# Mamba states on one Trainium2 core: 24 of the 64 products with C on POOL, chosen by unit

## The chip, the cores and the metric

The kernel runs on one core of one Trainium2 chip. A core has TensorE (PE: matmuls, into PSUM), VectorE (DVE), ScalarE (ACT), GpSimd (POOL) and SyncE (SP, which here only issues transfers). They run side by side and wait for one another on semaphores. The metric is the time of one execution in microseconds (us) on the device; lower is better.

## The reference

Two layers run over x of 128 sequences x 64 tokens x 256 features: an attention layer (16 heads of 16 features) and then a Mamba layer with 512 inner channels and 16 states. The change touches the states alone:

```python
def step(h, inp):
    dt_t, B_t, C_t, u_t = inp
    dA = jnp.exp(dt_t[:, :, None] * A)
    h = h * dA + (dt_t * u_t)[:, :, None] * B_t[:, None, :]
    y = jnp.einsum('bdn,bn->bd', h, C_t)
    return (h, y)
...
_, ys = jax.lax.scan(step, h0, seq)
y = jnp.transpose(ys, (1, 0, 2)) + u * D_param
y = y * jax.nn.silu(z)
```

So each of the 16 states of each channel is decayed, fed, multiplied with C and summed over the states.

## The kernel before

**Tiles and units.** A tile is 8 sequences, 512 tokens; there are 16 tiles. The states of one tile are worked through in 64 units of 128 partitions x 512 tokens: 4 chunks of 128 channels (`IC`), in each 4 groups of 4 states (`NG`), in each 4 quarters of 32 channels (`QD`). Unit k is chunk k // 16, group k // 4 % 4, quarter k % 4. Four units with the same chunk and group make a quad, n = k // 4.

**One unit.** ScalarE makes the decay da(k) = exp(...) into one of two PSUM banks (`decay`, L621; it waits for scan k-2). POOL makes bu(k) = (dt u) * B into a ring of 4 tiles in SBUF (`times_b`, L446; it waits for scan k-4). VectorE scans, hp(k) = scan(da(k), bu(k)), into a ring of 8 tiles in SBUF (`scan_unit`, L884). Then hp(k) is multiplied in place with C: on VectorE (`times_c`, L893), where it stands behind the next scan, or on POOL (`times_c` of POOL, L455), where it stands behind bu(k+4). When a quad has its four products, TensorE sums the states into a PSUM bank (`sum_states`, L1127). The scan of unit k waits until quad k // 4 - 2 is summed.

**What runs beside it.** While tile i is scanned, the same engines do the Mamba front part of tile i+1 ("middle": `conv` L857, `silu_u` L866, `step_size` L877 and others), the attention of tile i+2 and the first norm and projections of tile i+3 ("ahead"). Each engine has one hand-written order: the tuples at the head of the file say behind which unit each piece is issued, as `SHIFT_AT` for the scores on VectorE, `CONV_AT` and `SILU_AT` for the convolution and its gate (units 27 to 34), `BEHIND` for TensorE by quad. TensorE's products go through a ring of three PSUM banks (`front`). The last tiles have less beside the scan: tile 13 has no "ahead", tile 14 no attention, tile 15 only the scan.

**Which engine reads what.** The scan and the convolution take one input from PSUM and one from SBUF. L893 takes both inputs from SBUF (hp, c_rep), as do L866 (u2, pre) and L802, a tiny instruction that makes the shift of a norm. All of POOL's instructions read two tiles of SBUF.

**Which products POOL takes.** `POOL_C` lists quads: of each listed quad POOL takes the first unit. 12 quads are listed: units 0, 4, 8, 12, 16, 28, 36, 40, 44, 48, 52 and 60 of each tile.

Of the kernel before, what the change touches and what calls it, by code (L numbers as in the profile page):

```python
# [14 lines left out]
ALU = mybir.AluOpType  # L15
# [13 lines left out]
DC, IC, CC = D // P, DI // P, CE // P  # L29
# [3 lines left out]
NG = NS // SG  # L33
QD = P // SD
UNITS = IC * NG * QD
# [40 lines left out]
}  # L76

POOL_C = (0, 1, 2, 3, 4, 7, 9, 10, 11, 12, 13, 15)

# [52 lines left out]
def build(nc, d, out):  # L132
# [4 lines left out]
    with ExitStack() as ctx:  # L137
        def sb(name, *shape):
            return ctx.enter_context(nc.sbuf_tensor(name, list(shape), F32))[(slice(None),) * len(shape)]
# [4 lines left out]
        def sem(name):  # L144
            return ctx.enter_context(nc.semaphore(name))
# [38 lines left out]
        b_rep, c_rep = sb("b_rep", P, NG, TOK), sb("c_rep", P, NG, TOK)  # L184
# [41 lines left out]
        scanned, ch_ready, pool_ch, quad_summed = sem("scanned"), sem("ch_ready"), sem("pool_ch"), sem("quad_summed")  # L226
# [11 lines left out]
        def y_taken_before_out(i):  # L238

            return i * 3 + 4 if not isinstance(i, int) or i < TILES - 2 else 2 * TILES + i  # L240

        def pool_c(k):

            return sum(n * QD < k for n in POOL_C)

        def vec_c(k):

            return k - pool_c(k)
# [11 lines left out]
        def run(loop, body, first_hook=None, second_hook=None):  # L260

            scan, middle, attention, ahead = KINDS
            start = Work((ahead,), False, None, True, 0)
            body(-3, start)
            if first_hook:
                first_hook()
            work = Work((attention, ahead), False, start)
            body(-2, work)
            if second_hook:
                second_hook()  # L270
            work = Work((middle, attention, ahead), False, work)
            body(-1, work)
            work = Work((scan, middle, attention, ahead), False, work)
            body(0, work)
            front_per = len(work.front.at) // len(front)
            with loop(1, TILES - 3) as i:
                last = Work(work.kinds, True, None, False, i * front_per + (work.front.before - front_per))
                body(i, Work(work.kinds, True, last))
            n = TILES - 4
            work = Work(work.kinds, True, None, False, n * front_per + work.front.before)  # L280
            work = Work((scan, middle, attention), True, work)
            body(TILES - 3, work)
            work = Work((scan, middle), True, work)
            body(TILES - 2, work)
            work = Work((scan,), True, work)
            body(TILES - 1, work)
            body(TILES, Work((), True, work))
# [139 lines left out]
        @block.gpsimd  # L427
        def _(pool):
            pool.wait_ge(later_loaded, LATER_LOADS)

            def add_out_b(tile, s):

                if s == 0:
                    pool.wait_ge(res_loaded, tile * 16 + 16)
                nc.gpsimd.tensor_tensor(xt[:, s], xt[:, s], out_b_all[:], ALU.add).then_inc(xb_ready, 1)  # L435

            def times_b(i, before, products, k):

                c, g, q = k // (NG * QD), k // QD % NG, k % QD
                if g == 0 and q == 0:  # L440
                    pool.wait_ge(rep_ready[c % 2], i * 256 + (c // 2 + 1) * 128)
                if c == 0 and q == 0:
                    (before if g < 2 else products).taken(pool, f"B{g}")
                if k >= BU_RING or not isinstance(i, int) or i > 0:
                    pool.wait_ge(scanned, i * UNITS + (k + 1 - BU_RING))
                nc.gpsimd.tensor_tensor(bu[:, k % BU_RING], rep4[:, c % 2, 1, q], b_rep[:, g], ALU.mult).then_inc(bu_ready, 1)  # L446

            def times_c(i, before, products, n):

                k = n * QD  # L450
                if n < NG:
                    (before if n < 2 else products).taken(pool, f"C{n}")
                pool.wait_ge(scanned, i * UNITS + (k + 1))
                slot = hp[:, k % HP_RING]
                nc.gpsimd.tensor_tensor(slot, slot, c_rep[:, n % NG], ALU.mult).then_inc(pool_ch, 1)  # L455

            def times_step(j, products, m):

                products.taken(pool, f"DT{m}")
                pool.wait_ge(u_ready, j * IC + (m + 1))  # L460
                nc.gpsimd.tensor_tensor(stage[:, m % 2, 1], stage[:, m % 2, 0], u2[:, m], ALU.mult).then_inc(dtu_ready, 1)  # L461

            def add_x1(tile, s, out_before):

                pool.wait_ge(x1_loaded, tile * 16 + 16)
                pool.wait_ge(y_emptied[s], out_before + 1)
                part = gate[:, 2 * s:2 * s + 2]
                nc.gpsimd.tensor_tensor(part, part, x1_keep[:, 2 * s:2 * s + 2], ALU.add).then_inc(out_ready, 1)  # L468

            def body(i, work):  # L470
                for k in range(UNITS):
                    if work.scan:
                        times_b(i, work.last.front, work.front, k)
                        if k >= QD and k % QD == 0 and k // QD - 1 in POOL_C:
                            times_c(i, work.last.front, work.front, k // QD - 1)
                    if work.middle and k in DTU_AT:
                        times_step(i + 1, work.front, DTU_AT.index(k))
                    if work.tail and k in OUT_ADD_AT:
                        add_x1(i - 1, OUT_ADD_AT.index(k), y_taken_before_out(i))
                    if work.attention and k in ADD_AT:  # L480
                        add_out_b(i + 2, ADD_AT.index(k))
                if work.scan and IC * NG - 1 in POOL_C:
                    times_c(i, work.last.front, work.front, IC * NG - 1)

            run(pool.Fori, body)

        @block.scalar
        def _(act):
# [117 lines left out]
            def take_c(i, products, g):  # L606
                products.ready(act, f"C{g}")
                if not isinstance(i, int) or i > 0:
                    act.wait_ge(ch_ready, i * VEC_C - (VEC_C - vec_c(UNITS - NG * QD + QD * (g + 1))))
                    act.wait_ge(pool_ch, i * len(POOL_C) - (len(POOL_C) - pool_c(UNITS - NG * QD + QD * (g + 1))))  # L610
                nc.scalar.copy(c_rep[:, g], products.bank(f"C{g}")).then_inc(products.taken_sem(f"C{g}"), 1)
# [111 lines left out]
        def _(vec):  # L723
# [160 lines left out]
                v.tensor_tensor_scan(hp[:, k % HP_RING], da[k % 2][:], bu[:, k % BU_RING], 0.0, ALU.mult, ALU.add).then_inc(scanned, 1)  # L884

            def times_c(i, before, products, k):
                if k % QD == 0 and k // QD in POOL_C:
                    return
                if k < NG * QD and k % QD < 2:
                    (before if k < 2 * QD else products).taken(vec, f"C{k // QD}")  # L890
                vec.wait_ge(scanned, i * UNITS + (k + 1))
                slot = hp[:, k % HP_RING]
                v.tensor_tensor(slot, slot, c_rep[:, k // QD % NG], ALU.mult).then_inc(ch_ready, 1)  # L893
# [89 lines left out]
        def _(pe):  # L983
# [137 lines left out]
            def sum_states(i, n):  # L1121

                pe.wait_ge(ch_ready, i * VEC_C + vec_c(n * QD + QD))
                if n in POOL_C:
                    pe.wait_ge(pool_ch, i * len(POOL_C) + pool_c(n * QD + QD))
                for q in range(QD):
                    ins = t.matmul(acc[SD * q:SD * q + SD], sel_red[:], hp[:, (n * QD + q) % HP_RING], start=False, stop=(n % NG == NG - 1),  # L1127
                                   tile_position=(0, SD * q), skip_group_check=True)
                ins.then_inc(quad_summed, 1)
# [149 lines left out]
```

## Time and profile before

| what | us |
|---|---|
| median of 3 runs (2865.97 to 2875.47) | 2872.18 |
| the profiled execution | 2870.36 |
| its span, first to last instruction | 2868.6 |
| VectorE busy | 2540.1 (89%) |
| POOL busy | 2022.7 (71%) |
| PE busy | 2024.0 (71%) |
| ScalarE busy | 1630.9 (57%) |

The profile is of one execution. Busy time of an engine is the time in which one of its instructions runs, also where the instruction stands still inside, waiting for a port. "Idle before" is the time for which an engine had nothing to run, with the instruction whose end released it. Start times are from the span's start; two instructions that overlap a little are pipelined, so what one adds to its engine is the distance of starts, not its duration.

### The profile page before, as it was taken

The numbers are of one execution on the slowest core, as the hardware profiler recorded it, in microseconds if no ns is written. First come the engines' busy times: TensorE is split into PE (matmuls) and PEld (weight loads), VectorE is DVE, ScalarE is ACT, GpSimd is POOL, SyncE is SP. The second block draws the span as 40 slices with busy tenths as digits, with TensorE's granted clock in tenths as the row PEclk, the third lists the DMA queues.
The fourth block names the chain that finished last, engine by engine and source line by source line (L and its number), as shares of the span: only waits on it lengthen the run. The fifth ranks groups of instructions, "written<-read, shape, count | busy, mean of one in ns | idle before, by whom it ended". The sixth has DMA issues, their size and how long they took to land.

```text
span 2868.6 us, 38258 instructions
## 1 busy us (share of the span) xinstructions
PE 2024.0 (71%) x10696; PEld 939.6 (33%) x10696; DVE 2540.1 (89%) x3453; ACT 1630.9 (57%) x2901; POOL 2022.7 (71%) x1380
## 2 busy tenths in 40 slices
PE   5787686777768778676777778677676867766454
PEld 3543242332423334232333424234242333422111
DVE  1439999999899999999999999999999999999997
ACT  2456565655656466565646656565565656556542
POOL 0017785968768587776859778596876859688897
PEclk9788788888878778887878878778897877878765
DMA  3132224333323432323343232433242343323340
GB/s 119 32 95 61 63 63 97 96 82 79 87 54 81 96 96 67 95 66 74 81 96 93 69 75 54 91 96 90 75 93 54 71 96 88 82 74 89 88 105 13
DMA packets 166905, 227.86 MB, mean 79 GB/s; under 512 B 31089, under 2 KB 83217, under 8 KB 166738
## 3 DMA queue, kind: packets, MB, share of 16 engines
q1 hardware_dynamic: 163186, 222.43, 32.5%
q10 hardware_dynamic: 3552, 3.84, 0.4%
q14 instruction: 140, 1.15, 0.2%
q8 instruction: 27, 0.44, 0.1%
HBM read 175.24 MB, written 50.99 MB: 79 GB/s over the span
## 4 chain that ended last, share of the span: by engine, by line
POOL 38%; issue 33%; DVE 15%; PE 7%; ACT 5%; DMA 1%; POOLq 1%; DVEq 0%; SPq 0%; ACTq 0%
POOL bu L446 31%; DVE hp L884 6%; POOL hp L455 4%; DVE hp L893 3%; POOL xt L435 2%; POOL gate L468 1%; PE front L1018 1%; ACT da L621 1%; PE front L1050 1%; PE front L1046 1%; DVE pre L857 1%; DVE stats L793 1%; ACT z L512 1%; POOL stage L461 1%; PE front L1112 1%
## 5 line engine op out<-in xcount | busy, mean ns | idle before, releaser
L446 POOL TENSOR_TENSOR bu<-rep,b_rep 128x512 f32<-128x512 f32 x1024 | 1571.8, 1544 | 637.9 <-DVE hp L884 606.5
L884 DVE TENSOR_TENSOR_SCAN hp<-da,bu 128x512 f32<-128x512 f32 x1024 | 1235.0, 1211 | 145.1 <-ACT da L621 120.7
L621 ACT ACTIVATE da<-rep,a_col 128x504 f32<-128x504 f32 x1024 | 698.6, 685 | 493.6 <-DVE hp L884 472.1
L893 DVE TENSOR_TENSOR hp<-hp,c_rep 128x512 f32<-128x512 f32 x832 | 649.5, 782 | 0.0
L1127 PE MATMUL acc<-hp,sel_red 128*32 128x512 f32 x2048 | 367.1, 797 | 367.4 <-DVE hp L893 367.2
L1018 PE MATMUL front<-xm,w_in 128*128 128x512 f32 x512 | 305.3, 729 | 45.6 <-ACT stage L524 26.6
L455 POOL TENSOR_TENSOR hp<-hp,c_rep 128x512 f32<-128x512 f32 x192 | 255.4, 1330 | 0.0
L1127 PEld LDWEIGHTS acc<-hp,sel_red 128*32 128x32 f32 x2048 | 45.5, 122 | 558.1 <-DVE hp L893 305.9
L461 POOL TENSOR_TENSOR stage<-stage,u 128x512 f32<-128x512 f32 x64 | 102.6, 1603 | 155.0 <-DVE stage L877 155.0
L1012 PE MATMUL front<-ident,z 128*128 128x128 f32 x256 | 64.0, 416 | 170.6 <-ACT z L512 89.0
L1018 PEld LDWEIGHTS front<-xm,w_in 128*128 128x128 f32 x512 | 106.4, 230 | 213.8 <-issue 117.4
L1112 PE MATMUL front<-xd,sel_bc 96*128 96x512 f32 x256 | 158.2, 744 | 13.7 <-DVE prob L824 12.5
L1058 PE MATMUL front<-ident,prob 128*128 128x128 f32 x512 | 91.4, 307 | 100.5 <-DVE stage L877 98.3
L1046 PE MATMUL front<-mask_bias,sel_b 128*128 128x512 f32 x256 | 160.2, 712 | 2.9 <-DVE da L777 2.0
L530 ACT ACTIVATE prob<-prob 128x512 f32<-128x512 f32 x128 | 80.4, 628 | 130.3 <-DVE prob L824 130.3
L1050 PEld LDWEIGHTS front<-kk,qh 32*64 32x64 f32 x2048 | 116.4, 139 | 114.5 <-issue 114.5
L857 DVE SCALAR_TENSOR_TENSOR pre<-front,conv_w,pre 128x504 f32<-128x504 f32 (+2 forms) x192 | 140.5, 732 | 12.9 <-ACT pre L568 8.4
L1050 PE MATMUL front<-kk,qh 32*64 32x128 f32 x2048 | 148.7, 286 | 0.0
L821 DVE TENSOR_REDUCE smax<-front 128x8 f32<-128x512 f32 x128 | 87.3, 682 | 43.9 <-PE front L1050 43.9
L536 ACT COPY probT<-front 128x512 f32<-128x512 f32 x128 | 74.0, 578 | 89.1 <-PE front L1058 89.1
L1100 PE MATMUL front<-u,w_xp 128*96 128x512 f32 x128 | 95.4, 871 | 38.5 <-DVE u L866 38.5
L1058 PEld LDWEIGHTS front<-ident,prob 128*128 128x128 f32 x512 | 64.8, 156 | 164.3 <-issue 157.7
(113 smaller groups left out, 2954.9 us busy)
## 6 DMA issues: line engine op xcount, KB each, us to landing
rep<-staged SPq DMA_DIRECT2D x512, 256.0 KB, 6.2
staged<-stage SPq DMA_DIRECT2D x64, 512.0 KB, 3.9
xz<-in_x SPq DMA_DIRECT2D x16, 512.0 KB
xt<-in_x SPq DMA_DIRECT2D x16, 512.0 KB, 6.3
gate<-gate_rows SPq DMA_DIRECT2D x32, 256.0 KB, 3.9
x_rows<-xt SPq DMA_DIRECT2D x16, 512.0 KB, 4.8
x_keep<-x_rows SPq DMA_DIRECT2D x16, 512.0 KB, 4.6
out_x<-gate SPq DMA_DIRECT2D x16, 512.0 KB, 3.2
```

The lines of the kernel that those rows point to most:

```text
L446: nc.gpsimd.tensor_tensor(bu[:, k % BU_RING], rep4[:, c % 2, 1, q], b_rep[:, g], ALU.mult).then_inc(bu_ready, 1)
L455: nc.gpsimd.tensor_tensor(slot, slot, c_rep[:, n % NG], ALU.mult).then_inc(pool_ch, 1)
L621: nc.scalar.activation(seqs(da[k % 2][:])[:, :, 1:T], seqs(rep4[:, c % 2, 0, q])[:, :, 1:T], ACT.Exp, scale=a_col[:, u:u + 1]).then_inc(da ...
L857: ins = v.scalar_tensor_tensor(out=acc_u[:, :, sft:T], in0=x_u[:, :, 0:T - sft], scalar=conv_w[:, m, TAPS - 1 - sft:TAPS - sft], in1=acc_u ...
L884: v.tensor_tensor_scan(hp[:, k % HP_RING], da[k % 2][:], bu[:, k % BU_RING], 0.0, ALU.mult, ALU.add).then_inc(scanned, 1)
L893: v.tensor_tensor(slot, slot, c_rep[:, k // QD % NG], ALU.mult).then_inc(ch_ready, 1)
L1018: ins = t.matmul(products.bank(name)[:], w[:, c], rhs[:, c], start=(c == 0), stop=(c == DC - 1))
L1046: t.matmul(bnk[:].rearrange("p (s o m) -> p s o m", s=SUB, o=2), sel_b2[:], bias, start=True, stop=False, skip_group_check=True)
L1050: ins = t.matmul(bnk[T * b2:T * b2 + T, s * P:s * P + P], qh[rows, m, b * T:b * T + T], kk[rows, m, b].rearrange("p o m -> p (o m)"), star ...
L1058: ins = t.transpose(products.bank(f"T{pr}")[:, s * P:s * P + P], prob[:, pr % 2, s * P:s * P + P], ident[:])
L1112: t.matmul(products.bank(name)[:], sel_bc[:, g], xd[0:R + 2 * NS], start=True, stop=True).then_inc(group_ready, 1)
L1127: ins = t.matmul(acc[SD * q:SD * q + SD], sel_red[:], hp[:, (n * QD + q) % HP_RING], start=False, stop=(n % NG == NG - 1), tile_position=( ...
```

## The change

`POOL_C` lists units in place of quads, 24 of the 64 of each tile, and POOL and VectorE look a unit up in it. Twelve units of each tile move from VectorE to POOL: 1, 17, 18, 20, 21, 24, 25, 29, 30, 32, 33 and 34. The old twelve stay where they are. TensorE waits for POOL's count in each quad that has a product there. VectorE now waits for `c_rep` in each of the first 16 units that it multiplies, where it waited in the first two of each quad. On POOL a product with C still stands directly behind bu(k+4); a loop after the last unit takes what is listed of units 60 to 63.

```diff
--- before.py
+++ after.py
@@ -75,7 +75,7 @@
     14: ("B1", "C0", "C1"),
 }
 
-POOL_C = (0, 1, 2, 3, 4, 7, 9, 10, 11, 12, 13, 15)
+POOL_C = (0, 1, 4, 8, 12, 16, 17, 18, 20, 21, 24, 25, 28, 29, 30, 32, 33, 34, 36, 40, 44, 48, 52, 60)
 
 
 
@@ -241,7 +241,7 @@
 
         def pool_c(k):
 
-            return sum(n * QD < k for n in POOL_C)
+            return sum(n < k for n in POOL_C)
 
         def vec_c(k):
 
@@ -445,14 +445,13 @@
                     pool.wait_ge(scanned, i * UNITS + (k + 1 - BU_RING))
                 nc.gpsimd.tensor_tensor(bu[:, k % BU_RING], rep4[:, c % 2, 1, q], b_rep[:, g], ALU.mult).then_inc(bu_ready, 1)
 
-            def times_c(i, before, products, n):
-
-                k = n * QD
-                if n < NG:
-                    (before if n < 2 else products).taken(pool, f"C{n}")
+            def times_c(i, before, products, k):
+
+                if k < NG * QD:
+                    (before if k < 2 * QD else products).taken(pool, f"C{k // QD}")
                 pool.wait_ge(scanned, i * UNITS + (k + 1))
                 slot = hp[:, k % HP_RING]
-                nc.gpsimd.tensor_tensor(slot, slot, c_rep[:, n % NG], ALU.mult).then_inc(pool_ch, 1)
+                nc.gpsimd.tensor_tensor(slot, slot, c_rep[:, k // QD % NG], ALU.mult).then_inc(pool_ch, 1)
 
             def times_step(j, products, m):
 
@@ -471,16 +470,18 @@
                 for k in range(UNITS):
                     if work.scan:
                         times_b(i, work.last.front, work.front, k)
-                        if k >= QD and k % QD == 0 and k // QD - 1 in POOL_C:
-                            times_c(i, work.last.front, work.front, k // QD - 1)
+                        if k - QD in POOL_C:
+                            times_c(i, work.last.front, work.front, k - QD)
                     if work.middle and k in DTU_AT:
                         times_step(i + 1, work.front, DTU_AT.index(k))
                     if work.tail and k in OUT_ADD_AT:
                         add_x1(i - 1, OUT_ADD_AT.index(k), y_taken_before_out(i))
                     if work.attention and k in ADD_AT:
                         add_out_b(i + 2, ADD_AT.index(k))
-                if work.scan and IC * NG - 1 in POOL_C:
-                    times_c(i, work.last.front, work.front, IC * NG - 1)
+                if work.scan:
+                    for k in range(UNITS - QD, UNITS):
+                        if k in POOL_C:
+                            times_c(i, work.last.front, work.front, k)
 
             run(pool.Fori, body)
 
@@ -884,9 +885,9 @@
                 v.tensor_tensor_scan(hp[:, k % HP_RING], da[k % 2][:], bu[:, k % BU_RING], 0.0, ALU.mult, ALU.add).then_inc(scanned, 1)
 
             def times_c(i, before, products, k):
-                if k % QD == 0 and k // QD in POOL_C:
+                if k in POOL_C:
                     return
-                if k < NG * QD and k % QD < 2:
+                if k < NG * QD:
                     (before if k < 2 * QD else products).taken(vec, f"C{k // QD}")
                 vec.wait_ge(scanned, i * UNITS + (k + 1))
                 slot = hp[:, k % HP_RING]
@@ -1121,7 +1122,7 @@
             def sum_states(i, n):
 
                 pe.wait_ge(ch_ready, i * VEC_C + vec_c(n * QD + QD))
-                if n in POOL_C:
+                if pool_c(n * QD + QD) > pool_c(n * QD):
                     pe.wait_ge(pool_ch, i * len(POOL_C) + pool_c(n * QD + QD))
                 for q in range(QD):
                     ins = t.matmul(acc[SD * q:SD * q + SD], sel_red[:], hp[:, (n * QD + q) % HP_RING], start=False, stop=(n % NG == NG - 1),
```

## Rows read from the trace of the kernel before

**Rows 1.** Waits of VectorE, whole run: us in total, times, longest us

```profile
DVE hp L884 <- ACT da L621: 120.7, 99, 2.6
...
DVE hp L884 <- POOL bu L446: 13.0, 3, 10.5
```

**Rows 2.** Busy time by window: units 0-15, 16-35, 36-63 of tile 7; 16-35 of 14, 15

```profile
core 0: us, PE busy (x) PEld busy (x) DVE busy (x) ACT busy (x) POOL busy (x), PEclk, DMA share, GB/s
1401.30:1440.70 39.40, 29.50 (x136) 15.96 (x133) 34.86 (x47) 26.46 (x53) 29.22 (x21) 0.91 0.19 40
1440.70:1506.30 65.60, 46.31 (x284) 21.00 (x282) 62.44 (x97) 33.53 (x65) 35.99 (x24) 0.77 0.46 105
1506.30:1571.40 65.10, 49.02 (x251) 20.35 (x250) 60.74 (x72) 41.38 (x66) 61.10 (x43) 0.81 0.30 81
2620.20:2673.90 53.70, 26.67 (x76) 8.49 (x76) 52.29 (x71) 27.89 (x53) 37.39 (x25) 0.75 0.51 118
2759.90:2799.90 40.00, 12.95 (x44) 1.96 (x44) 38.69 (x43) 13.94 (x21) 38.88 (x26) 0.54 0.64 144
```

**Rows 3.** Groups by line, units 16-35 of tile 7: count | busy us, mean ns | idle

```profile
L893 DVE TENSOR_TENSOR hp<-hp,c_rep 128x512 f32<-128x512 f32 x19 | 12.7, 666 | 0.0
...
L446 POOL TENSOR_TENSOR bu<-rep,b_rep 128x512 f32<-128x512 f32 x21 | 33.9, 1614 | 30.2 <-DVE hp L884 29.8
```

**Rows 4.** VectorE in order of time, tile 7: start us, us, instruction [idle <-releaser]

```profile
1408.90 0.63 DVE L802 SCALAR_TENSOR_TENSOR shift<-mv,rstd 128x4 f32<-128x4 f32 x1
...
1447.19 0.14 DVE L802 SCALAR_TENSOR_TENSOR shift<-mv,rstd 128x4 f32<-128x4 f32 x1
...
1449.79 0.67 DVE L893 TENSOR_TENSOR hp<-hp,c_rep 128x512 f32<-128x512 f32 x1
...
1450.37 0.68 DVE L898 TENSOR_TENSOR yz<-zs,acc 128x512 f32<-128x512 f32 x1
...
1458.96 1.39 DVE L815 TENSOR_TENSOR vv<-front,v_mask 64x512 f32<-64x512 f32 x2
...
1468.40 1.23 DVE L884 TENSOR_TENSOR_SCAN hp<-da,bu 128x512 f32<-128x512 f32 x1 [0.95 <-ACT da L621]
...
1480.77 0.67 DVE L866 SCALAR_TENSOR_TENSOR u<-u,pre 128x512 f32<-128x512 f32 x1
...
1481.35 1.22 DVE L802 SCALAR_TENSOR_TENSOR shift<-mv,rstd 128x4 f32<-128x4 f32 x1
...
1483.82 1.23 DVE L884 TENSOR_TENSOR_SCAN hp<-da,bu 128x512 f32<-128x512 f32 x1 [1.24 <-ACT da L621]
...
1485.54 1.75 DVE L866 SCALAR_TENSOR_TENSOR u<-u,pre 128x512 f32<-128x512 f32 x1
...
1498.10 1.75 DVE L866 SCALAR_TENSOR_TENSOR u<-u,pre 128x512 f32<-128x512 f32 x1
...
1502.09 1.15 DVE L866 SCALAR_TENSOR_TENSOR u<-u,pre 128x512 f32<-128x512 f32 x1
...
1517.22 1.22 DVE L884 TENSOR_TENSOR_SCAN hp<-da,bu 128x512 f32<-128x512 f32 x1 [2.60 <-ACT da L621]
```

**Rows 5.** POOL in order of time, units 28-30 of tile 7

```profile
1478.64 1.26 POOL L455 TENSOR_TENSOR hp<-hp,c_rep 128x512 f32<-128x512 f32 x1
...
1480.93 1.63 POOL L446 TENSOR_TENSOR bu<-rep,b_rep 128x512 f32<-128x512 f32 x1 [1.03 <-DVE hp L884]
...
1485.12 1.62 POOL L446 TENSOR_TENSOR bu<-rep,b_rep 128x512 f32<-128x512 f32 x1 [2.56 <-DVE hp L884]
```

**Rows 6.** TensorE in order of time, tile 7

```profile
1460.40 1.11 PE L1012 MATMUL front<-ident,z 128*128 128x128 f32 x4 [1.82 <-DVE vv L815]
...
1503.30 1.93 PE L1100 MATMUL front<-u,w_xp 128*96 128x512 f32 x2 [2.25 <-DVE u L866]
```

**Rows 7.** ScalarE in order of time, tile 7, before unit 25

```profile
1466.77 0.59 ACT L536 COPY probT<-front 128x512 f32<-128x512 f32 x1 [1.61 <-PE front L1058]
```

**Rows 8.** POOL in order of time, units 18-27 of tile 15

```profile
2769.84 16.73 POOL L446 TENSOR_TENSOR bu<-rep,b_rep 128x512 f32<-128x512 f32 x10
```

## The prediction

> **What bounds the kernel now.** I read the waits of VectorE first. In the whole run its scan waited 120.7 us for the decay of ScalarE and only 13.0 us for POOL's bu, 10.5 of it in one wait [rows 1]: VectorE, busy 89%, sets the pace, with a few meeting points with ScalarE, and POOL is not on the path. Next the windows [rows 2]. A tile in the middle of the run takes 39.4 + 65.6 + 65.1 = 170.1 us. In the middle stretch, units 16 to 35, VectorE is busy 62.4 of 65.6 us and POOL only 36.0; in the last stretch POOL is busy 61.1 of 65.1. Eleven of the twelve moved products lie in the middle stretch, one (unit 1) in the first, none in the last. So the question is what VectorE's time is worth in units 16 to 35, and what POOL's additional work there disturbs.
>
> **What one product costs.** On VectorE the step from the start of an L893 to the next instruction is 1450.37 - 1449.79 = 0.58 us [rows 4]; its 19 instructions in the stretch average 666 ns [rows 3], so none is held up there. On POOL one takes 1.26 us [rows 5]. Eleven more are 13.9 us, and POOL idles 30.2 us in the stretch, nearly all of it waiting for a scan [rows 3]. There is room on POOL.
>
> **What the two engines do to each other.** An L866 that starts as a scan ends takes 0.67 us, and the bu that POOL begins 0.16 us later takes 1.63 [rows 4, 5]. Where a kept L893 stands between scan and L866, POOL's bu starts at 1485.12, ahead of the L866 of 1485.54, and that takes 1.75 [rows 4, 5]: it stood still until the bu ended at 1485.12 + 1.62 = 1486.74. A 4-element L802 takes 0.14 us with POOL idle and 1.22 behind a bu [rows 4]. So a VectorE instruction with two SBUF inputs and a POOL instruction exclude each other, the first one wins, and the second adds its own time after it. The Trainium skill, "SBUF — State Buffer", Who interferes with whom, says just this of two-input VectorE instructions against GpSimd reads; these rows agree. Two things follow. A moved product can hold up those that stay on VectorE (seven L893 in the stretch), by 0 to 1.26 us each. But a moved L893 also leaves the first place after its scan to the L866 behind it, which then takes 0.67 in place of 1.75.
>
> **The sum over a tile, in VectorE's order.** The durations are those above; where POOL is at a given moment I followed, with 1.26 us for each POOL instruction and exclusion as above, and those values are estimates.
> - Unit 1: 0.58 less. Behind it stands L802, already held by POOL (0.63 against 0.14 us [rows 4]), and it stays held a little longer since POOL's next bu keeps its place. I keep 0.35; ends 0 and 0.58.
> - Units 17, 18, 20: 3 x 0.58 = 1.74 up to the second L815 of unit 21 [rows 4]. POOL now does C(17), an L468 and C(18) in a row, so bu(23) comes late and the kept product 19 meets it: about 0.75 lost (ends 0 and 1.26). Left: 1.0.
> - Unit 21: nothing. The transposes that follow L815 on TensorE start at 1460.40, released by it [rows 6]; behind them come sums and more transposes, a copy by ScalarE that waited for TensorE [rows 7], and the decay for which scan 25 waits 0.95 us at 1468.40 [rows 4]. This chain of TensorE and ScalarE moves as a whole with L815, so what VectorE saves between L815 and scan 25 only lengthens its wait.
> - Units 24, 25: 1.16 less, but POOL then has C(24), bu(29) and C(25) in one piece and the kept product 26 stands about 0.9 (ends 0 and 1.26). Left: 0.25, in all 1.25 at the convolutions of units 27 and 28. Scan 30's wait of 1.24 us for ScalarE [rows 4] stays: its chain begins at L802 in unit 29, which is in VectorE's own order and comes 1.25 earlier.
> - Unit 29: 0.58, and the L866 behind it becomes first after scan 30: 1.75 - 0.67 = 1.08 more [rows 4]. Unit 30: 0.58. Unit 32: 0.58, and again 1.08 at the L866 of 1498.10 [rows 4]. Unit 33: 0.58; the last L866 (1.15 us now [rows 4]) meets C(33) and becomes about 1.4, -0.25. Sum 4.2.
> - Unit 34: nothing. The last L866 releases TensorE's last x_dbl product at 1503.30 [rows 6], and from there TensorE and ScalarE lead to scan 40, which waits 2.60 us [rows 4]. That chain moves with L866; product 34 lies behind it.
>
> Sum: 0.35 + 1.25 + 4.2 = 5.8 us of 170.1. The other edits cost nothing: the semaphore waits that VectorE adds in units 0 to 15 are for copies long made by ScalarE, and TensorE's sum of a quad still waits last for the quad's fourth unit, which is VectorE's in every quad and comes after POOL's; if POOL fell two units behind the scan, that cover would be gone and the next front products would come late. No transfer and no queue is moved. In units 36 to 63, where POOL is full, nothing is changed, and POOL enters them as before since it is tied to the scan by its ring of 4.
>
> **The last tiles.** Tile 13 has the same L866s but no norm in unit 29: about 5.5 us. Tile 14: units 16 to 35 take 53.7 us with POOL busy 37.4 [rows 2]; the additional 13.9 us nearly fill it, and the time before scan 25 hangs on TensorE and ScalarE, so I take 4. Tile 15 has only the scan: 40.0 us with POOL busy 38.9 [rows 2], and ten units there step with POOL, 16.73 us for ten bu, 1.67 each [rows 8], which is 1.26 for bu and 0.41 in which L893 has the port. A moved product adds 1.26 and gives back 0.41: 11 x 0.85 = 9.4, less 1.1 us of POOL idle: 8 us slower.
>
> **Sum and forecast.** 13 x 5.8 + 5.5 + 4 - 8 = 77 us. The profiled execution, 2870.4 with 1.8 us outside its span, becomes 2793; it lies 1.8 us below the median of the runs, so I forecast 2795, 2.7% faster.
>
> **Rivals.**
> - *The kept instructions pay.* If all seven kept L893 of the stretch and the L802 of unit 17 meet POOL half-way (0.63 us each, 5.0 us) in place of the 1.65 counted above, and the two L866 gain nothing because POOL is late by the 1 us that separates them (-2.2), a tile gains 5.8 - 3.4 - 2.2 = 0.2 to 2.4; with 2 us the run is 2872 - 13 x 2 - 5 (tiles 13 and 14) + 8 = 2849. For it: POOL goes from 36 to nearly 46 us of busy time in a stretch of 60. Against it: POOL may run four units ahead of the scan and in this stretch waited for the scan before nearly each bu [rows 3], so it has as much to lose before it is late.
> - *All of it comes through.* If TensorE and ScalarE are not as stiff as I read them (units 21 and 34 count) and the kept products meet nothing, a tile gains 12 x 0.58 + 2 x 1.08 = 9.1: 2872 - 14 x 9.1 - 5 (tile 14) + 8 = 2748.
> - *The port becomes the bound: slower.* Each move makes the port busier by 0.85 us. In units 16 to 35 it is taken for 35 x 1.26 + 7 x 0.41 + 4 x 0.4 = 49 us after the change. It decides where VectorE and ScalarE alone would need less than that; with 60 us in the full tiles it does so only if the kept two-input instructions each wait out a whole POOL instruction: 11 x 1.26 = 13.9 lost, less the 2.6 that the L866s lose already, against 6.4 won: 4.9 us slower per tile, about 2872 + 14 x 4.9 + 8 = 2949. Tile 15 shows it, the full tiles have 10 us of room. The Trainium skill, "Perfetto Trace Analysis", Optimizing Scalar/DVE Operations, warns that moving work between these two engines might not help since they share a port; by that the outcome would be this rival or the first.
> - *The change hardly does what it says.* If POOL's product were late for the quad's sum, TensorE would give its wait from VectorE to POOL and the scan its wait to TensorE: time within 0.3% of before. The four units between product and need speak against it.
>
> **How the numbers follow.** Forecast with its neighbourhood (gain of 4 to 7.5 us per full tile) 0.62; kept instructions pay 0.16; all comes through 0.11; port bound 0.06; no effect 0.05. I call 0.3% (8.6 us) the least that a measurement of this kernel can tell from no change. The first rival lies mostly above that bound: faster 0.87, same 0.07, slower 0.06. For the range I take the high end at a gain of 2.3 us per full tile, 2845, and the low end close to the second rival, 2750.
>
> **What the profile after would show.** Right: in units 16 to 35 of a full tile 60 us in place of 65.6, the first and third blocked L866 at 0.67, the seven kept L893 at some 0.9 on average with the long ones at 19 and 26, scan 25 and scan 40 with longer waits for ScalarE than 0.95 and 2.60, POOL idle 13 us in the stretch, the other two stretches at 39 and 65, tile 15 some 8 us longer. Wrong: L866 still at 1.75 (POOL late), scans that wait for POOL's bu in full tiles, or TensorE's sums that wait for L455 with VectorE waiting for front products.

## The result and the profile after

The changed kernel takes 2769.85 us (median of 4 runs, 2766.75 to 2770.88) against 2870.43 us of the kernel before in runs beside it: a ratio of 0.9647, interval 0.9628 to 0.9666, 3.5% faster. The forecast of 2795 us lay 25 us above that.

The profiled execution took 2766.75 us with a span of 2765.0. The page of the changed kernel, its first part (busy us, share of the span, instructions):

```profile
PE 2008.1 (73%) x10696; PEld 932.4 (34%) x10696; DVE 2423.1 (88%) x3261; ACT 1630.5 (59%) x2901; POOL 2203.1 (80%) x1572
```

VectorE has 117 us less to do and POOL 180 more; VectorE still sets the pace. Its waits in the changed kernel (us in total, times, longest) show the same meeting points as before [rows 1]:

```profile
DVE hp L885 <- ACT da L622: 128.9, 107, 2.3
...
DVE hp L885 <- POOL bu L446: 21.6, 9, 10.5
```

The scan waits 8.2 us more for ScalarE and 8.6 us more for POOL. The waits put down to POOL are the 10.5 at the very first scan, as before, one of 1.23 in tile 15, and seven of 1.15 to 1.61 at the first scan of a full tile. There the scan waited 1.05 to 1.82 before too, mostly put down to TensorE or ScalarE: over tiles 1 to 12 these first scans wait 15.6 us in place of 14.0, 1.6 more in all. Busy time by window in the changed kernel, the stretches of [rows 2] (units 0-15, 16-35 and 36-63 of tile 7, then units 16-35 of tiles 14 and 15; us, PE, PEld, DVE, ACT and POOL busy with counts, PEclk, DMA share, GB/s):

```profile
1343.60:1383.60 40.00, 33.63 (x136) 18.03 (x133) 34.65 (x47) 25.65 (x51) 30.10 (x22) 0.81 0.19 39
1383.60:1441.70 58.10, 44.57 (x293) 20.78 (x293) 54.69 (x85) 32.88 (x64) 46.43 (x34) 0.82 0.50 118
1441.70:1506.70 65.00, 47.88 (x246) 19.21 (x242) 60.85 (x72) 41.28 (x66) 61.26 (x43) 0.82 0.32 82
2511.30:2561.10 49.80, 27.29 (x75) 8.36 (x76) 46.91 (x59) 27.40 (x52) 46.56 (x34) 0.73 0.56 127
2649.20:2691.80 42.60, 12.66 (x43) 2.13 (x44) 32.88 (x31) 13.27 (x20) 42.60 (x33) 0.50 0.61 133
```

Units 16 to 35 of tile 7 fell from 65.6 to 58.1 us, where 60 was forecast; the stretches beside them hardly moved (39.4 to 40.0 and 65.1 to 65.0). In tile 14 the stretch lost 3.9 us. In tile 15 it grew, and POOL is busy for all of its 42.60 us. The groups of units 16 to 35 of tile 7, after:

```profile
L894 DVE TENSOR_TENSOR hp<-hp,c_rep 128x512 f32<-128x512 f32 x8 | 6.4, 796 | 0.0
...
L446 POOL TENSOR_TENSOR bu<-rep,b_rep 128x512 f32<-128x512 f32 x20 | 29.4, 1478 | 12.5 <-DVE hp L885 12.4
...
L454 POOL TENSOR_TENSOR hp<-hp,c_rep 128x512 f32<-128x512 f32 x13 | 16.9, 1300 | 0.0
```

The kept products average 796 ns against 666 in [rows 3]: they are held up, though not by much. POOL's idle time fell from 30.2 to 12.5 us. VectorE of the changed kernel in order of time, tile 7 (start us, us, instruction, [idle <-releaser]), beside [rows 4]:

```profile
1348.19 0.69 DVE L822 TENSOR_REDUCE smax<-front 128x8 f32<-128x512 f32 x1 [0.52 <-PE front L1051]
...
1351.23 0.87 DVE L803 SCALAR_TENSOR_TENSOR shift<-mv,rstd 128x4 f32<-128x4 f32 x1
...
1396.90 1.29 DVE L894 TENSOR_TENSOR hp<-hp,c_rep 128x512 f32<-128x512 f32 x1
...
1404.51 1.22 DVE L885 TENSOR_TENSOR_SCAN hp<-da,bu 128x512 f32<-128x512 f32 x1 [1.23 <-ACT da L622]
...
1413.02 0.86 DVE L894 TENSOR_TENSOR hp<-hp,c_rep 128x512 f32<-128x512 f32 x1
...
1421.23 0.67 DVE L867 SCALAR_TENSOR_TENSOR u<-u,pre 128x512 f32<-128x512 f32 x1
...
1424.27 1.22 DVE L885 TENSOR_TENSOR_SCAN hp<-da,bu 128x512 f32<-128x512 f32 x1 [1.24 <-ACT da L622]
1425.41 0.67 DVE L867 SCALAR_TENSOR_TENSOR u<-u,pre 128x512 f32<-128x512 f32 x1
...
1435.70 0.67 DVE L867 SCALAR_TENSOR_TENSOR u<-u,pre 128x512 f32<-128x512 f32 x1
...
1437.99 1.27 DVE L867 SCALAR_TENSOR_TENSOR u<-u,pre 128x512 f32<-128x512 f32 x1
...
1452.12 1.22 DVE L885 TENSOR_TENSOR_SCAN hp<-da,bu 128x512 f32<-128x512 f32 x1 [2.26 <-ACT da L622]
```

Two gates that took 1.75 us take 0.67, and the last one 1.27. The kept product 19 waits out the rest of a POOL instruction (1.29), product 26 waits less (0.86). Scan 30 waits 1.24 us as before. Scan 40 waits 2.26 and not longer than its 2.60, and the 1.23 at 1404.51 is a new wait, at scan 23. The first two rows are from units 0 to 3; they come up at unit 1 below.

**Where the time went.** The starts of the scans in the two traces divide the 103.6 us between the spans of the profiled executions. From the first scan to the end of the last it is 2633.1 us before and 2538.1 after, 95.0 less: 92.8 gained in the 13 full tiles, 0 to 12 (7.1 each), 7.3 in tile 13 and 3.1 in tile 14, and 8.1 lost in tile 15 (119.0 to 127.1 us). The first scan started at 207.7 us and not 216.1; that is no effect of the change, since executions of one and the same kernel start it near 208 or near 216. TensorE's granted clock goes with it: between 183 and 203 us it is 1.00 in the five profiled executions, of all the runs here, that start by 209.6 us, and 0.57 to 0.62 in the eight that start at 214.7 or later. When the changed kernel ran once more (2779.62 us, below), its first scan started at 217.2, tile 13 took 3.6 us longer, and tiles 0 to 12 again gained 7.1 us each. So the first median of the changed kernel, some 100 us below the kernel before, may have part of its gain from an early start; the second is 92 us below, where the forecast had 77.

Over tiles 2 to 11 the mean gain, step by step (us per tile, from the scan of the row above to the scan named):

| step of the prediction | forecast | measured |
|---|---|---|
| unit 1 (scan 16) | 0.35 | 0.06 |
| units 17, 18, 20, 21 (scan 25) | 1.0 | 1.15 |
| units 24, 25 (scan 30) | 0.25 | 0.80 |
| unit 29 and the freed gate (scan 31) | 1.66 | 1.68 |
| unit 30 (scan 32) | 0.58 | 0.60 |
| unit 32 and the freed gate (scan 34) | 1.66 | 1.67 |
| unit 33 less the last gate's loss (scan 35) | 0.33 | 0.49 |
| unit 34 and the chain to scan 40 | 0 | 0.93 |
| the rest of the tile | 0 | -0.21 |
| sum | 5.8 | 7.17 |

### The profile page after: what moved, and what is told of

Read it like the earlier page. It is cut to its first block, busy times and chain, and to the rows that moved or that the text cites. A ratio compares the mean times of both kernels' runs of the same rounds, so it can differ in the third digit from the quotient of the medians.

```text
span 2765.0 us, 38434 instructions
## 1 busy us (share of the span) xinstructions
PE 2008.1 (73%) x10696; PEld 932.4 (34%) x10696; DVE 2423.1 (88%) x3261; ACT 1630.5 (59%) x2901; POOL 2203.1 (80%) x1572
## 3 DMA queue, kind: packets, MB, share of 16 engines
q14 instruction: 140, 1.15, 0.2%
## 4 chain that ended last, share of the span: by engine, by line
POOL 47%; issue 27%; DVE 12%; PE 7%; ACT 5%; POOLq 1%; DMA 0%; DVEq 0%; SPq 0%; ACTq 0%
POOL bu L446 33%; POOL hp L454 10%; DVE hp L885 5%; DVE hp L894 2%; POOL xt L435 2%; PE front L1019 1%; ACT da L622 1%; PE front L1047 1%; PE front L1051 1%; PE acc L1128 1%; DVE pre L858 1%; POOL gate L467 1%; DVE stats L794 1%; POOL stage L460 1%; ACT z L513 1%
## 5 line engine op out<-in xcount | busy, mean ns | idle before, releaser
L446 POOL TENSOR_TENSOR bu<-rep,b_rep 128x512 f32<-128x512 f32 x1024 | 1514.3, 1490 | 360.4 <-DVE hp L885 339.1
L894 DVE TENSOR_TENSOR hp<-hp,c_rep 128x512 f32<-128x512 f32 x640 | 545.0, 853 | 0.0
L454 POOL TENSOR_TENSOR hp<-hp,c_rep 128x512 f32<-128x512 f32 x384 | 506.3, 1319 | 0.0
L1139 PE MATMUL yb<-w_op,yz 128*128 128x256 f32 x512 | 117.2, 388 | 0.8 <-DVE yz L899 0.8
```

The costliest lines, as they stand in the source:

```text
L454: nc.gpsimd.tensor_tensor(slot, slot, c_rep[:, k // QD % NG], ALU.mult).then_inc(pool_ch, 1)
```

## The experiments

Unless a listing says otherwise each is the changed kernel with another list; ratios are against the kernel before, run beside it.

**The new code with the old list.**

```diff
-POOL_C = (0, 1, 4, 8, 12, 16, 17, 18, 20, 21, 24, 25, 28, 29, 30, 32, 33, 34, 36, 40, 44, 48, 52, 60)
+POOL_C = (0, 4, 8, 12, 16, 28, 36, 40, 44, 48, 52, 60)
```

> The code of the changed kernel with the old twelve units (0, 4, 8, 12, 16, 28, 36, 40, 44, 48, 52, 60) on POOL. Theory: the whole gain comes from the twelve moved products, so this one gives the time of before, about 2870 us, and its first scan starts where the one of before starts or within a few us of it. Rival: part of the gain (the changed kernel starts its first scan 8.4 us earlier) belongs to the new code itself: then about 2862.

Measured: 2870.28 us, ratio 1.0003 (0.9993 to 1.0013). VectorE's additional semaphore waits are worth nothing; all of the gain is in the list. Its first scan started at 209.6 us, with the work of the kernel before; tiles 0 and 1 then took 6.8 us longer than in that kernel's trace, so here the early start brought nothing.

**Two products of each kind.** Units 29 and 32 each stand between a scan and a gate; units 30 and 33 don't. Both pairs are added to the old list.

```diff
-POOL_C = (0, 4, 8, 12, 16, 28, 36, 40, 44, 48, 52, 60)
+POOL_C = (0, 4, 8, 12, 16, 28, 29, 32, 36, 40, 44, 48, 52, 60)
```

> The old twelve units and, of the moved ones, only 29 and 32: those behind whose scan an L866 (the gate of the convolution, two SBUF inputs) then comes first. Theory of the shared port: 0.58 us each for the product and 1.08 us each for an L866 of 0.67 in place of 1.75, 3.3 us per tile in 15 tiles, tile 15 some 1.7 us slower: about 2822. Rival, only VectorE's own instruction time counts: 2 x 0.58 x 15 = 17 us, about 2853.

Measured: 2817.96 us, ratio 0.9816 (0.98 to 0.9832), 52.6 us faster.

```diff
-POOL_C = (0, 4, 8, 12, 16, 28, 36, 40, 44, 48, 52, 60)
+POOL_C = (0, 4, 8, 12, 16, 28, 30, 33, 36, 40, 44, 48, 52, 60)
```

> The old twelve units and, of the moved ones, only 30 and 33: those with no L866 directly behind. Theory of the shared port: only the products' own time, 0.58 and 0.3 to 0.58 us per tile, in 15 tiles, tile 15 some 1.7 us slower: about 2856. Rival, a product is worth the same wherever it is taken away: as much as 29 and 32.

Measured: 2863.21 us, ratio 0.9965 (0.9951 to 0.9979), 7 us faster.

VectorE in order of time, tile 7, the gates of the kernel with 29 and 32 moved:

```profile
1459.34 0.67 DVE L867 SCALAR_TENSOR_TENSOR u<-u,pre 128x512 f32<-128x512 f32 x1
...
1470.22 0.67 DVE L867 SCALAR_TENSOR_TENSOR u<-u,pre 128x512 f32<-128x512 f32 x1
```

and of the kernel with 30 and 33 moved:

```profile
1485.36 1.75 DVE L867 SCALAR_TENSOR_TENSOR u<-u,pre 128x512 f32<-128x512 f32 x1
...
1497.31 1.75 DVE L867 SCALAR_TENSOR_TENSOR u<-u,pre 128x512 f32<-128x512 f32 x1
```

The same number of products moved is worth seven times as much in the medians, and 3.35 us per tile against 0.97 between scan 25 and scan 36, where it leaves the first place behind a scan to a gate. Not all of the rest is the port: behind scan 36, the way to scan 40 is 0.53 us shorter with 29 and 32 moved and 0.03 with 30 and 33, by TensorE's clock (below). The rival that a product is worth only its own 0.58 us falls for these two. This is the exclusion of the Trainium skill, "SBUF — State Buffer", Who interferes with whom; the rows agree, and add that it can be turned to use by moving the instruction in front of the one that is blocked.

**Units 17 to 25 alone, and the list without 21 and 34.**

```diff
-POOL_C = (0, 4, 8, 12, 16, 28, 36, 40, 44, 48, 52, 60)
+POOL_C = (0, 4, 8, 12, 16, 17, 18, 20, 21, 24, 25, 28, 36, 40, 44, 48, 52, 60)
```

> The old twelve units and, of the moved ones, only 17, 18, 20, 21, 24 and 25. Theory: of 6 x 0.58 = 3.5 us per tile the late kept products 19 and 26 and the chain from L815 to scan 25 leave 2.0, as the trace after shows at scan 30 (2.01 earlier): 14 x 2 - 5 (tile 15) = 23 us, about 2847. Rival, nothing is absorbed: 14 x 3.5 - 5 = 44 us, about 2826. Rival, scan 30 and scan 40, which wait for ScalarE anyway, absorb all of it: about 2870.

Measured: 2857.24 us (2847.78 to 2874.49 in 10 runs), ratio 0.9965 (0.9944 to 0.9985), 13 us and not 23. The trace has 2.38 us per tile gained at scan 30 and only 1.83 left at scan 40. What lies between is the chain from the last gate over TensorE's last x_dbl product to scan 40. The windows of two tiles of this one execution, from the end of the last gate to scan 40 (columns as in the windows above):

```profile
1155.40:1172.20 16.80, 12.50 (x54) 5.02 (x54) 10.93 (x13) 8.50 (x14) 9.05 (x6) 0.70 0.00 0
...
1831.40:1844.60 13.20, 8.04 (x54) 3.54 (x54) 10.77 (x14) 8.52 (x14) 9.07 (x6) 0.99 0.00 0
```

The same 54 matmuls take 12.50 us at a granted clock of 0.70 and 8.04 at 0.99, and the stretch is 3.6 us longer; VectorE, ScalarE and POOL do the same work in both. So a gain ahead of the chain can be given back in it, by TensorE's clock. Added up, the three experiments (2.38 up to scan 30, then 3.35 and 0.97) give 6.7 us at scan 36, where the changed kernel has 7.03 less 0.58 for unit 34, 6.45.

```diff
-POOL_C = (0, 1, 4, 8, 12, 16, 17, 18, 20, 21, 24, 25, 28, 29, 30, 32, 33, 34, 36, 40, 44, 48, 52, 60)
+POOL_C = (0, 1, 4, 8, 12, 16, 17, 18, 20, 24, 25, 28, 29, 30, 32, 33, 36, 40, 44, 48, 52, 60)
```

> The changed kernel with units 21 and 34 back on VectorE (22 of 64). Theory of the forecast: both lie between the release of a TensorE and ScalarE chain and the scan that waits for it (scan 25, scan 40), so they are worth nothing in a full tile, and tile 15 gains 1.7 us: about 2769 us, as the changed kernel (2770). Rival, each is worth its 0.58 us: 2770 + 14 x 1.16 - 1.7 = 2784.

Measured: 2777.96 us (2771.3 to 2785.22), ratio 0.9681 (0.9668 to 0.9693). The changed kernel, run once more beside the next ones, took 2779.62 (below), so the two units together bring nothing that these runs resolve. In the traces they are not both zero. Without unit 21 on POOL the wait of scan 23 for ScalarE is 0.37 us on average; in the four traces that have it there it is 0.95 to 1.05: what the product saves, the wait takes back. From scan 16 to scan 25 the tile takes 25.9 us without it and 25.9 to 26.3 with it, so no loss by it is shown. The chain to scan 40 is 0.4 us longer without unit 34 (13.3 against 12.9).

**TensorE's clock in the chain.** To the kernel before, a repeat of the first x_dbl product is added; its result is written over.

```diff
--- before.py
+                    if m == 0:
+                        t.matmul(products.bank("XD")[0:R + 2 * NS, :], w_xp[:, m], u2[:, m], start=True, stop=True)
```

> The kernel before, in which TensorE does the first of the four x_dbl products twice (the first result is overwritten by the second), so that it idles some 0.6 us in place of 2.3 ahead of the last one. Nothing is left out. Theory of the clock: in the trace before, ten of thirteen tiles have a granted clock of 0.82 between x_dbl and scan 39 and 13.9 us from the last L866 to scan 40, the others 1.0 and 13.2; with the shorter idle all have 1.0 and 13.2 or less: 10 x 0.7 = 7 to 10 us faster, about 2861 to 2864. Rival, the shorter chain of the changed kernel has another cause than TensorE's clock: the time of before, 2870, or more, since TensorE has more to do.

Measured: 2857.66 us (2853.1 to 2865.38), ratio 0.995 (0.9937 to 0.9962): one more product per tile, and 12.7 us less. TensorE in order of time, tile 7, in the kernel before (the first row of the chain is in [rows 6]):

```profile
1496.27 4.77 PE L1100 MATMUL front<-u,w_xp 128*96 128x512 f32 x6
...
1505.01 1.92 PE L1046 MATMUL front<-mask_bias,sel_b 128*128 128x512 f32 x2
```

and with the repeat (L1101 is the repeat):

```profile
1492.86 2.02 PE L1101 MATMUL front<-u,w_xp 128*96 128x512 f32 x2
1494.67 3.00 PE L1102 MATMUL front<-u,w_xp 128*96 128x512 f32 x6
...
1499.87 1.10 PE L1102 MATMUL front<-u,w_xp 128*96 128x512 f32 x2 [2.21 <-DVE u L866]
1500.81 1.02 PE L1046 MATMUL front<-mask_bias,sel_b 128*128 128x512 f32 x2
```

The last product falls from 1.93 to 1.10 us and the mask bias from 1.92 to 1.02, TensorE is granted 1.0 from the last product to scan 39 in all 13 full tiles, and last gate to scan 40 takes 13.2 us (12.9 in tile 0) where it took 13.9 to 14.0 in nine of the 13 before. One thing was not as expected: the idle time in front of the last product is still 2.21 us in tile 7, against 2.25 [rows 6], and 1.3 to 2.3 over the tiles; and before, four of the 13 were granted 1.0 after a wait of 2.29. So that wait alone doesn't decide the clock. What the longer run ahead of it and what the shorter waits do was not separated. The profiled execution was the longest of the six runs (2865.38) and shows 3.9 us of the gain in the scans, so how the rest is spread is not shown.

**Tile 15 with the old list.** Only in the last tile POOL goes back to its twelve units. The same edit ran twice, the second time beside the changed kernel itself.

```diff
+POOL_C_LAST = (0, 4, 8, 12, 16, 28, 36, 40, 44, 48, 52, 60)
...
+        def on_pool(i):
+            return POOL_C_LAST if isinstance(i, int) and i == TILES - 1 else POOL_C
...
-                        if k - QD in POOL_C:
+                        if k - QD in on_pool(i):
```

(likewise in POOL's last loop, in VectorE's `times_c` and in the counts that TensorE waits for)

> The changed kernel with the old twelve units on POOL in tile 15 alone, where nothing runs beside the scan. Theory of the shared port: tile 15 goes back from 127.1 to 119.0 us, all else stays: 2770 - 8 = 2762. Rival: the 8 us are an end effect of the whole run and not of the list in this tile: 2770.

Measured: 2769.4 us (2760.09 to 2771.4), ratio 0.9631 (0.9617 to 0.9645).

> The changed kernel with the old twelve units in tile 15, once more. In its first run tile 15 took 119.5 us in place of 127.1, while the median of the run was not clearly lower, and its trace began the first scan 8.5 us later than that of the changed kernel. Theory: that start is an accident of the run (seen at 208 or at 215 to 218 us in kernels with the same start), so beside the control the median is lower by some 8 us, about 2762. Rival: the time won in tile 15 is lost elsewhere in this kernel: no difference to the control.

Measured: 2770.08 us (2760.45 to 2771.1), ratio 0.9641 (0.9624 to 0.9658).

> The changed kernel once more, as a control beside the next two on the same chip: 2770 us, within 3.

Measured: 2779.62 us (2773.41 to 2785.51), ratio 0.9676 (0.9658 to 0.9694), with the first scan at 217.2 us. Tile 15 in one window, in the changed kernel:

```profile
2618.70:2745.80 127.10, 51.21 (x185) 14.46 (x184) 115.26 (x112) 46.68 (x71) 125.43 (x88) 0.61 0.28 60
```

and with the old list in it:

```profile
2621.80:2741.40 119.60, 51.60 (x186) 14.11 (x184) 117.08 (x124) 46.45 (x71) 116.09 (x76) 0.60 0.30 64
```

Twelve more POOL instructions (88 for 76) cost POOL 9.34 us, 0.78 each (0.85 in the prediction's sum), and the tile 7.5. In the medians it is 9.5 us against the changed kernel beside it, of which the start may be a part (207.6 against 217.2 us in the profiled executions); against the first runs it isn't seen. What the tile gains is shown by its own windows alone.

**Other lists.** Both with the old twelve in tile 15.

```diff
-POOL_C = (0, 1, 4, 8, 12, 16, 17, 18, 20, 21, 24, 25, 28, 29, 30, 32, 33, 34, 36, 40, 44, 48, 52, 60)
+POOL_C = (0, 4, 8, 10, 12, 14, 16, 17, 18, 20, 24, 25, 27, 28, 29, 30, 31, 32, 33, 36, 40, 44, 48, 52, 60)
```

> The changed kernel with the old twelve in tile 15, units 1, 21 and 34 back on VectorE, and 10, 14, 27 and 31 on POOL (25 of 64). Theory: 27 and 31 stand ahead of a convolution with no meeting point between, 0.58 us each; 10 and 14 are worth 0.4 to 0.58 each before scan 25; giving back 1 costs 0.1; tile 15 gains 8: 2770 - 8 - 14 x (1.16 + 0.9 - 0.1) = 2735. Rival, POOL comes too late with two more products in units 24 to 34, the kept 26 and the L866s pay: 2760 or more.

Measured: 2758.72 us (2754.83 to 2763.24), ratio 0.9613 (0.9599 to 0.9627). Faster than the changed kernel, yet far from what was expected. VectorE in order of time, tile 7, with this list:

```profile
1417.44 1.30 DVE L871 SCALAR_TENSOR_TENSOR u<-u,pre 128x512 f32<-128x512 f32 x1
...
1421.11 1.22 DVE L889 TENSOR_TENSOR_SCAN hp<-da,bu 128x512 f32<-128x512 f32 x1 [1.24 <-ACT da L626]
```

and POOL:

```profile
1416.92 1.27 POOL L458 TENSOR_TENSOR hp<-hp,c_rep 128x512 f32<-128x512 f32 x1
```

Unit 27 on POOL gains 0.6 us by scan 29, but makes POOL's C(28) late: it starts at 1416.92, ahead of the first gate, which takes 1.30 where it took 0.67, and at scan 30 most of the gain is gone. Unit 10 saves 0.5 us at scan 12 that is gone at scan 15: ahead of it VectorE waits some 0.85 us for TensorE's scores in most tiles, where it waited 0.37 before. Unit 14 leaves some 0.4 at scan 25, by this trace and the next (1.60 us gained there against 1.15). Unit 31 keeps its 0.6. The last list leaves 27 and 14 out and 34 in:

```diff
-POOL_C = (0, 1, 4, 8, 12, 16, 17, 18, 20, 21, 24, 25, 28, 29, 30, 32, 33, 34, 36, 40, 44, 48, 52, 60)
+POOL_C = (0, 4, 8, 10, 12, 16, 17, 18, 20, 24, 25, 28, 29, 30, 31, 32, 33, 34, 36, 40, 44, 48, 52, 60)
```

> The old twelve in tile 15; in the other tiles the changed list without 1 and 21 and with 10 and 31 (24 of 64). Theory: 31 is worth 0.6 us per tile as in the trace of the kernel with the other list (scan 33), 34 stays since it was worth some 0.4 there, 10 is worth 0.5 before scan 12 of which part survives scan 25; 27 is left out because scan 30 took back what it gained. About 2770 - 8 - 14 x (0.6 + 0.2) = 2751, a little below the kernel with the other list (2759). Rival: the clock of TensorE behind the attention scores makes tiles differ by 2 us and hides it: 2755 to 2762.

Measured: 2761.97 us (2749.46 to 2764.49), ratio 0.9601 (0.958 to 0.9621). The two lists can't be told apart; both lie below the changed kernel and the kernel before. Part of that is tile 15: against the changed list with the old twelve there (2769.4 and 2770.08) they are 11 and 8 us faster in the medians.

## Why the prediction came out as it did

- **What bounds the kernel: right.** VectorE sets the pace, POOL had room in units 16 to 35 (12.5 us idle left, 13 forecast), and full tiles wait hardly more for POOL: the sign of being wrong "scans that wait for POOL's bu in full tiles" shows at first scans alone, and those wait only 1.6 us more in all (above).
- **What one product costs, and the freed gates: right.** 1.68, 0.60 and 1.67 us where 1.66, 0.58 and 1.66 stood, and the pair 29, 32 against the pair 30, 33 (3.35 against 0.97 us) shows what the gates add; their 2 x 1.08 are 2.2 of the 7.2 us per tile. The last gate became 1.27 (forecast 1.4).
- **Units 24 and 25: too low by 0.55.** The step "the kept product 26 stands about 0.9" failed: it takes 0.86 to 1.1 us, 0.2 to 0.4 over its 0.67. POOL then has three instructions in a row, but the waiting product gets in between two of them. In the changed kernel, POOL in order of time, tile 7:

```profile
1412.07 1.26 POOL L446 TENSOR_TENSOR bu<-rep,b_rep 128x512 f32<-128x512 f32 x1
1413.29 1.72 POOL L454 TENSOR_TENSOR hp<-hp,c_rep 128x512 f32<-128x512 f32 x1
```

  The product starts at 1413.02, waits until bu ends at 1413.33 and works; it is C(25) that stands, 1.72 us. The hand-followed POOL was right to some tenths of a microsecond only, and here that was the size of the term.
- **Unit 1: 0.35 as forecast in seven of the ten tiles, 0.06 on average.** In tiles 4, 7 and 10 the gain is more than lost: scan 16 comes 0.50 to 0.83 us later than before, since VectorE waits 0.52 to 0.88 us for TensorE's scores (0.52 at 1348.19 in tile 7), where it waited in none of the ten before. L803, the instruction named in the step, takes 0.87 in place of 0.63: its loss was bounded rightly. TensorE's clock, which the step left out, is what differs. The scores of tile 7 and, below them, of tile 8 in the changed kernel:

```profile
1346.17 1.97 PE L1051 MATMUL front<-kk,qh 32*64 32x128 f32 x16
...
1507.86 1.09 PE L1051 MATMUL front<-kk,qh 32*64 32x128 f32 x16
```

  The 2.5 us from the first scan of each of the two tiles, granted 0.50 and 1.00:

```profile
1343.60:1346.10 2.50, 2.50 (x6) 0.50 (x2) 2.48 (x5) 1.20 (x2) 1.18 (x1) 0.50 1.06 226
1506.70:1509.20 2.50, 2.50 (x23) 1.44 (x20) 2.50 (x5) 2.48 (x5) 1.19 (x1) 1.00 1.05 212
```

- **Unit 34 at nothing, "that chain moves with L866": the largest miss, 0.93 us per tile.** The chain moved and became shorter, 12.9 us in tiles 1 to 12 (12.5 in tile 0). TensorE in order of time, tile 7 of the changed kernel, beside [rows 6]:

```profile
1439.32 1.10 PE L1101 MATMUL front<-u,w_xp 128*96 128x512 f32 x2 [0.74 <-DVE u L867]
1440.26 1.02 PE L1047 MATMUL front<-mask_bias,sel_b 128*128 128x512 f32 x2
...
1443.84 1.07 PE L1128 MATMUL acc<-hp,sel_red 128*32 128x512 f32 x8 [0.48 <-DVE hp L894]
```

  The last product takes 1.10 us in place of 1.93, after a wait of 0.74 in place of 2.25. The clock granted in those microseconds stands in two windows, of the kernel before:

```profile
1503.30:1507.00 3.70, 3.70 (x6) 1.11 (x8) 3.58 (x5) 1.80 (x3) 1.14 (x1) 0.54 0.00 0
```

  and after:

```profile
1439.30:1442.40 3.10, 3.08 (x21) 1.65 (x22) 2.98 (x4) 1.68 (x3) 2.82 (x3) 1.00 0.00 0
```

  0.54, near the lower level of 1.2 GHz, against 1.00, the full 2.4. The repeated product in the kernel before, with VectorE's list unchanged, shortens the chain in the same way, from 13.9 to 13.2 us, so TensorE's clock alone can do that part, some 0.5 of the 0.93 on average. The other 0.4 is unit 34 itself: TensorE's sum waits 0.48 us for product 35, and without 34 on POOL the chain takes 13.3 us.
- **Unit 21 at nothing: right in the amount, another wait.** It was to be lost in the wait of scan 25; it is lost in that of scan 23 (0.37 us without it on POOL, 1.05 with it).
- **"Scan 25 and scan 40 with longer waits": wrong.** Scan 25 waits 0.39 on average in place of 0.79 and scan 40 2.26 in place of 2.52 (2.60 in tile 7). What VectorE saves shows up at scan 23 as a wait of 1.05 on average, where it was 0.03, and at scan 40 the quicker chain took it back.
- **The kept products: right on average (0.84 over the seven, 0.9 forecast).** The long one was 19, as said; 26 wasn't.
- **The last tiles: right for tiles 15 and 14.** Tile 15 takes 8.1 us more (8 forecast), tile 14 3.1 less (4); tile 13, 7.3 less, was put at 5.5, and gained 3.7 in the second execution of the changed kernel. The warning of the Trainium skill, "Perfetto Trace Analysis", Optimizing Scalar/DVE Operations, that moving work between these two engines might not help, holds in the one tile where POOL is full (125.43 of 127.10 us) and in none of the full ones.

The sum: 17 us more from the 13 full tiles (92.8 for 75.4), 1.8 more from tile 13 and 0.9 less from tile 14 make 95 for 77; 8.4 us of the profiled execution are the start. Of the rivals none came: a tile gained neither 2 us (kept instructions pay) nor 9.1 (all comes through), and the port sets the pace in tile 15 alone. By the time alone, 2769.85 lies nearer to the second rival's 2748 than to the forecast; it is the gain per tile, 7.1 in a neighbourhood of 4 to 7.5, that parts them. That the sum per tile is off by only 1.4 us is partly luck, since its misses partly cancel: units 24, 25 and the chain to scan 40 gave 1.5 more than forecast, unit 1 and the rest of the tile 0.5 less.

**Open.** Why TensorE's clock is low between 183 and 203 us in some executions and not in others, and what of TensorE's work decides the clock that it is granted after a wait, was not separated further. Up to 3 us of the difference in the start lie ahead of 183 us and are not explained.

## What to carry to other kernels

When two engines share a port, don't price an instruction by its duration: look at who stands behind it in the queue, since moving a 0.58 us product away gave another 1.08 us wherever a two-input instruction could then start as the scan ended. A chain that hangs on a moved event doesn't only move with it: check whether an engine on it gets another clock when its waits change, in its favour (some 0.5 us per tile at scan 40 here) or not (0.3 on average at the scores ahead of scan 2). Where a list is chosen by unit, choose it by tile too; the last tile, with only the scan, lost 8 us by the list that won 7 in each of the full ones.

## What was not expected of the hardware

- A repeated, useless product of TensorE per tile made the kernel before 12.7 us faster (2857.66 against 2870.34 us). A granted clock of 1.0 in the chain to scan 40 gives 0.7 us in each of nine tiles; the rest is not accounted for.
- One and the same program started its first scan at 207.7 us in one execution and at 217.2 in another, with TensorE granted 1.00 or some 0.6 between 183 and 203 us.
- The same chain, same instructions, in one execution: 13.2 to 16.8 us, at granted clocks from 0.99 to 0.70.
- VectorE's waiting product takes the port between two POOL instructions that follow each other without a gap (0.86 us for the product, 1.72 for the POOL instruction behind it, against 0.67 and 1.26 alone).
